# A cross-attention and FFN kernel on one core: norms of group 3 on ScalarE, first places a slot later, a reordered ramp

## What was changed

There are three parts. First, the ramp: the fillers multiply a tile of ones, written by DVE's first instruction, ten products instead of eight at the start; DVE takes the statistics of all four images of group 1 before the first scan; PE computes scores(0) ahead of `turn_m(0)` and turns `xn` of group 1 ahead of the spread for image 1, and ACT copies that turn ahead of slot 0 instead of behind decay(1). Second, `xn` of group 3 is made by ACT as an activation with scale and bias (`norm_last`), at the end of its slots 2 to 5; DVE makes the bias for the four images in one small operation in slot 2 (`nb_q`). Third, the first place of groups 2 and 3 goes from slots 5 and 9 to slots 6 and 10, where two places now stand one behind the other, and PE's `turn_am` of these groups goes behind `turn_o` in the slot.

```diff
-                if g == 2:
-                    pe.wait_ge(xn_late, GB)
-                else:
-                    pe.wait_ge(xn_ready, GB * g)
+                pe.wait_ge(xn_late if g == 2 else xn_last, GB)
...
-                    pe.matmul(pF[FB - 1][:, 0, 0:128], ident[:, :], ident[:, :], start=True, stop=True)
+                    pe.matmul(pF[FB - 1][:, 0, 0:128], ones[:, :], ones[:, :], start=True, stop=True)
+            pe.wait_ge(ones_ready, 1)
+            keep_busy(10)
             pe.wait_ge(ident_ready, 1)
-            keep_busy(8)
...
+            scores(0)
             pe.wait_ge(a_taken, 1)
             turn_m(0)
-            scores(0)
+            pe.wait_ge(xn_ready, 2 * GB)
+            pe.wait_ge(turned_out, 1)
+            turn_xn(GB, GB, pO)
             spread_never(1)
             spread_max(1, 0)
             spread_max(1, 1)
-            pe.wait_ge(xn_ready, 2 * GB)
-            pe.wait_ge(turned_out, 1)
-            turn_xn(GB, GB, pO)
...
-                if prepare and k == 1 and g > 0:
-                    turn_am(g + 1)
...
                     turn_o(n - 1)
+                if prepare and k == 1 and g > 0:
+                    turn_am(g + 1)
...
+            def norm_last(j):
+                n = 3 * GB + j
+                act.wait_ge(q_shift, 1)
+                act.wait_ge(turned, 5)
+                act.activation(xn[:, n % (2 * GB)], xs[:, n], ACT.Identity, bias=nb_q[:, j:j + 1],
+                               scale=rs_q[:, n:n + 1]).then_inc(xn_last, 1)
...
             take_m(0)
+            turn_out(5, qcT[:, 1, :, 0], pO[:, :])
...
-                if n == 0:
-                    turn_out(5, qcT[:, 1, :, 0], pO[:, :])
...
+                if 2 <= n < 2 + GB:
+                    norm_last(n - 2)
...
+            dve.memset(ones[:, :], 1.0).then_inc(ones_ready, 1)
...
-            q_span(GB, 2)
+            q_span(GB, GB)
             gate_scans(0)
-            q_span(GB + 2, 2)
...
-                if n >= 2:
-                    norm_q(n + 3 * GB - 2)
+                if n == 2:
+                    dve.wait_ge(q_rstd, B)
+                    dve.scalar_tensor_tensor(out=nb_q[:, :], in0=mv_q[:, 3 * GB:B, 0], scalar=-1.0,
+                                             in1=rs_q[:, 3 * GB:B], op0=ALU.mult, op1=ALU.mult).then_inc(q_shift, 1)
...
+            def places_of_slot(n):
+                if n % GB == 1:
+                    return ()
+                if n % GB == 2:
+                    return (n + LEAD - 1, n + LEAD)
+                return (n + LEAD,)
...
-                for i in (() if n == 1 else (GB, GB + 1) if n == 2 else (n + LEAD,)):
+                for i in places_of_slot(n):
                     place(i)
```

More of the change, by code:

```diff
@@ L85, in xattn_ffn @@
         ident = sb("ident", [128, 128])
+        ones = sb("ones", [128, 128])
         ident_neg = sb("ident_neg", [128, 128])
@@ L114, in xattn_ffn @@
         rs_q = sb("rs_q", [128, B])
+        nb_q = sb("nb_q", [128, GB])
         qcT = sb("qcT", [128, 2, GB, 2, S])
@@ L163, in xattn_ffn @@
         lns_ready = sem("lns_ready")
+        ones_ready = sem("ones_ready")
         ident_ready = sem("ident_ready")
@@ L179, in xattn_ffn @@
         xn_late = sem("xn_late")
+        q_shift = sem("q_shift")
+        xn_last = sem("xn_last")
         vals_ready = sem("vals_ready")
@@ L801, in norm_q @@
                 dve.wait_ge(q_stats, n + 1)
-                if n == 3 * GB:
-                    dve.wait_ge(turned, 5)
                 e = n % (2 * GB)
```

## The program it belongs to

```python
q = _layernorm(x); k = v = ctx
ifg = concat([q, k, v]); ig = ifg @ igate_w.T + igate_b; fg = ifg @ fgate_w.T + fgate_b
cs = cumsum(log_sigmoid(fg))
log_D = where(tril, cs[:, :, None] - cs[:, None, :], -inf) + ig[:, None, :]
m = max(log_D, axis=-1)
D = exp(log_D - m)
C = (q_h @ k_h.T / sqrt(16)) * D
h = (C / (maximum(abs(C.sum(-1)), exp(-m)) + EPS)) @ v_h
x = x + _layernorm(h) * ln_scale
y = _layernorm(x); y = concat([y, -y])
y = relu(s0 * y @ w0) * 2; y = relu(s1 * y @ w1) * 2; y = s2 * y @ w2
out = x + y
```

## Where the time went without the edit

| what | us |
|---|---|
| median of 3 runs (125.87 to 126.78) | 126.75 |
| the profiled execution's own time | 126.7 |
| its span, first to last instruction | 125.0 |
| PE busy in it | 107.9 (86%) |
| DVE busy | 99.0 (79%) |
| ACT busy | 74.6 (60%) |
| POOL busy | 73.6 (59%) |

### Its profile

The page is one execution under the profiler, slowest core; times in us unless marked ns, Lnnn a source line. Parts: engine busy times, 40 slices in busy tenths (PEclk is TensorE's granted clock), DMA queues, the critical chain, the costliest instruction groups (busy, mean ns, idle before and its releaser), DMA issues.

```text
span 125.0 us, 3345 instructions
## 1 busy us (share of the span) xinstructions
PE 107.9 (86%) x1135; PEld 79.7 (64%) x1135; DVE 99.0 (79%) x288; ACT 74.6 (60%) x175; POOL 73.6 (59%) x147
## 2 busy tenths in 40 slices
PE   4999998999948593999999789999999979879890
PEld 4887975866534452676768384765747649678770
DVE  5674588598999999787999889899899989752741
ACT  4035666877597496478477945782794282755240
POOL 5496578987988728897842889888051333350000
PEclk9999999999999999999999999999999999999998
DMA  3646156224986742884675296695500100101011
GB/s 78 180 107 191 37 157 168 42 57 52 202 139 127 143 93 53 157 138 75 131 126 100 42 176 115 144 168 97 121 0 5 42 0 5 42 0 42 5 42 42
DMA packets 13008, 11.38 MB, mean 91 GB/s; under 512 B 2096, under 2 KB 11456, under 8 KB 12992
## 3 DMA queue, kind: packets, MB, share of 16 engines
q0 software_dynamic: 1728, 6.29, 28.3%
q1 hardware_dynamic: 10128, 4.53, 14.5%
q10 hardware_dynamic: 1136, 0.35, 1.2%
HBM read 8.94 MB, written 1.25 MB: 82 GB/s over the span
## 4 chain that ended last, share of the span: by engine, by line
PE 59%; DVE 13%; issue 9%; ACT 9%; POOL 6%; DMA 2%; DVEq 0%; POOLq 0%; ACTq 0%
PE pF L508 18%; PE pS L418 8%; PE pO L432 5%; PE pF L486 4%; PE pF L403 4%; PE pO L439 3%; PE pG L373 2%; DMA xs<-in_x 2%; ACT oT L671 2%; PE pF L500 2%; DVE cmat L842 2%; POOL maxb L1076 2%; ACT dmat L664 2%; ACT dmat L648 2%; DVE x L904 2%
## 5 line engine op out<-in xcount | busy, mean ns | idle before, releaser
L508 PE MATMUL pF<-h,w 128*128 128x256 f16 x248 | 29.4, 273 | 0.0
L950 DVE SCALAR_TENSOR_TENSOR h<-pF,h 128x512 f16<-128x512 f32 x31 | 20.9, 684 | 8.2 <-ACT h L705 8.2
L705 ACT ACTIVATE h<-pF 128x512 f16<-128x512 f32 x31 | 17.5, 593 | 14.4 <-PE pF L508 14.4
L508 PEld LDWEIGHTS pF<-h,w 128*128 128x128 f16 x248 | 23.8, 98 | 2.7 <-issue 0.2
L842 DVE SCALAR_TENSOR_TENSOR cmat<-pS,dmat 128x1024 f32<-128x1024 f32 x15 | 18.2, 1215 | 0.3 <-PE pS L418 0.3
L418 PE MATMUL pS<-q_heads,qcT 64*128 64x512 f32 x64 | 18.1, 641 | 0.0
L1109 POOL TENSOR_TENSOR x2p<-x,x2p 128x128 f16<-128x128 f32 x16 | 8.5, 531 | 14.9 <-ACT x2p L685 14.9
L1076 POOL TENSOR_SCALAR_AFFINE_SELECT maxb<-aT 128x1024 f32<-128x1024 f32 x12 | 13.5, 1126 | 5.6 <-ACT em L629 5.6
L432 PEld LDWEIGHTS pO<-cmat,vals 128*32 128x32 f32 x256 | 6.2, 109 | 12.1 <-issue 6.5
L1081 POOL DMA_DIRECT2D maxb<-running_max x12 | 11.5, 960 | 3.6 <-POOL maxb L1076 3.6
L664 ACT ACTIVATE dmat<-maxb 128x1024 f32<-128x1024 f32 x12 | 12.8, 1066 | 1.2 <-DMA maxb<-running_max 1.2
(11 more groups left out here) (137 smaller groups left out, 211.1 us busy)
## 6 DMA issues: line engine op xcount, KB each, us to landing
maxb<-running_max POOLq DMA_DIRECT2D x12, 512.0 KB, 5.3
out<-outb SPq DMA_DIRECT2D x7, 128.0 KB, 1.8
xs<-in_x SPq DMA_DIRECT2D x3, 256.0 KB, 3.1
cs_in<-in_ctx SPq DMA_DIRECT2D x3, 256.0 KB, 3.9
q_heads<-qcT SPq DMA_DIRECT2D x24, 32.0 KB, 2.1
xs<-in_x SPq DMA_DIRECT2D x2, 128.0 KB, 3.2
cs_in<-in_ctx ACTq DMA_DIRECT2D x1, 256.0 KB, 3.6
k_in<-in_L_ffn_k SPq DMA_DIRECT2D x1, 256.0 KB, 3.7
```

The costliest lines, as they stand in the source:

```text
L508: last = pe.matmul(place, w1[:, k, columns], h1[:, k, part], start=(k == 0 and part == 0), stop=(k == FT - 1 and part == 1))
L705: act.activation(hidden(f, m, 0), ffn_place(f, m), ACT.Relu).then_inc(ffn_high, 1)
L950: dve.scalar_tensor_tensor(out=hidden(f, m, 1), in0=ffn_place(f, m), scalar=0.0, in1=hidden(f, m, 0), op0=ALU.max, op1=ALU.subtract).then_ ...
```

## On the chip

The kernel now needs 1.0% less time.

The changed kernel takes 126.14 us in the median of 20 runs (124.31 to 127.33), against 126.8 for the kernel before on the same chip. The ratio is 0.9895, with a 95% interval from 0.9851 to 0.9939: about 1.3 us faster. The two medians alone differ by 0.7. The profiled execution took 125.38 us with a span of 123.5, against 126.7 and 125.0. The ratios here leave out runs over 1.5% above the fastest of their kernel, which is why a ratio and two medians can differ.

What follows compares the result with a forecast made beforehand. It took PE's serial chain to bound the ramp, DVE 29.5 to 43.0 us, PE from 80.5, with stalls between. Terms -0.05 - 0.7 + 0.25 + 0.15 = -0.35 took 126.7 to 126.35 us; range 124.7 to 127.3.

Steps and rivals of the forecast that it cites:

- One sign of being wrong: Ramp: the prediction is wrong if the transposes of ctx of group 0 already take near 272 ns.
- +0.3 for gates(0): Ramp: ten filler products instead of eight end later, so gates(0) starts 0.3 us later; bounds 0 and +0.4.
- rival 1: Ramp: the clock rises sooner, max_row comes about 1.4 us earlier, total 124.95 us; chance 0.26.
- -0.35 for the idle time before gates(1): Ramp: ACT copies the turned xn ahead of decay(1), so PE's 0.35 us idle before gates(1) goes.
- The term of -0.7: Slots 3 to 5: of DVE's 1.0 us saved by moving norms, 0.7 arrives, ACT's later take_o(4) limiting; bounds 0 and -1.0.
- rival 2: Slots 3 and 4: ACT takes DVE's place as limit, all of the 0.7 goes, total 127.05 us; chance 0.14.
- The stall under the select: Slot 4: DVE's xn, lengthened 0.46 us under POOL's select, is saved, but the 0.46 might move to another row.
- 2.16 goes, late next is oT and then DVE's low part: Slot 6: PE's 2.16 us wait for x2p goes, but oT(5) and DVE's low part limit; nothing added to the earlier 0.7.
- +0.25 forecast: Slot 9: turn_am behind turn_o no longer fills PE's wait for oT(8), costing 0.25 us.
- -0.85 and a return to +0.15: Slots 10 and 11: PE gets on 0.85 us sooner, then waits 1.5 for x2p(7), net +0.15.
- 3: Rival: maxb(8) and maxb(12) land late, decided by a landing over 5.9 us, total 128.25 us; chance 0.08.
- 4: Rival: PE waits less for x2p in slots 10 and 11, up to 0.85 us kept, total 125.5; chance 0.12.

Runs made afterwards that it cites:

- e4: Kernel before plus the norms part and the places part (with turn_am), its old ramp kept; ratio 0.9874, median 124.71 us.
- e1: Kernel before plus the ramp part alone; ratio 1.0003, span 124.6 us.
- e9: Changed kernel without ACT's four norms of group 3, xn of group 1 turned in their place; ratio 0.9896 to before, fastest span 122.2 us.
- e5: Kernel before with DVE's scaling of w0 in slot 3 put behind image 1's residual and its statistics; ratio 0.9990.
- e7: Changed kernel with turn_am of group 3 back ahead of turn_x2 in slot 9; ratio 0.9893 to before, span 123.2 us.
- e3: Kernel before plus the places part alone (first places a slot later, turn_am behind turn_o); ratio 0.9967.
- e2: Kernel before plus the norms part alone (xn of group 3 from DVE to ACT); ratio 0.9916, span 123.2 us.
- e6: Changed kernel with POOL's memsets of vals ahead of its first q_scale; ratio 0.9867 to before, fastest span 122.6 us.
- e10: e8 plus a wait keeping POOL's memset of q_heads behind DVE's four norms of group 0; ratio 1.0014 to before.
- e11: e10 with the old ramp; ratio 1.0003 to before.
- e8: Changed kernel with the edits of e6 and e7 together; ratio 0.9819 to before, fastest span 122.3 us.
- e12: Kernel before with POOL's memset of vals early and its memset of q_heads waiting for the four norms; ratio 1.0116.

## Afterwards

### Why the prediction was right, and where not

The forecast was 126.35 us, a gain of 0.35; the ratio says 1.3. The median, 126.14, lies 0.2 from the forecast, and that closeness is luck: it lies between two groups of runs, near 124.5 and near 126.3 (last section), and the terms were off in both directions. The measured time lies in the range, but the likeliest class, within 1%, was missed by a little: the ratio is 1.05% under one, with an interval on both sides of that bound.

**Part 1, the ramp.** One sign of being wrong that the prediction names came true: the transposes of ctx of group 0 took 273 ns each. +0.3 for gates(0) was forecast and +0.47 measured (9.49 against 9.02), but for another reason. The clock rose sooner, as in rival 1, and the memset race took it back. That the early rise is no work of the new fillers is shown by e4: with the old ones the same transposes took 0.60 at 6.65, and gates(0) stood at 8.51. -0.35 for the idle time before gates(1) held: it is gone at 20.32. The step that failed is that DVE's second norms would be 0.4 late and otherwise unchanged. They start at 7.02 instead of e4's 6.85, behind copies that are late themselves, while the memset of `vals` stands at 7.33 instead of 7.30: a lead of 0.31 instead of 0.45 over it. Like with like, up to scores(2): where the rise is late, the new ramp gains 0.30 (e1 25.02, before 25.32); where it is early, it loses 0.52 through the caught norms (after 24.87, e4 24.35). In the whole the part is worth nothing, by e1 and by e4 against the full change.

**Part 2, the norms.** max_row was forecast ready near 41.8 and was ready at 41.63, in a slot that began 0.28 sooner. The term of -0.7 was mis-sized: slots 4 and 5 gained 1.28. What limited the forecast was ACT, with take_o(4) at 42.45 and the FFN at 43.9; they came at 41.75 and 42.98. I let slot 3's activation push everything behind it. But ACT idles before the gates' logarithms in slot 4, 0.62 before and 0.78 after, so that delay was absorbed, and only slot 4's own 0.48 could count; the other 0.26 is the earlier start. The step that failed here is the wait: I had PE in slot 5 waiting for ACT's oT, and that sign did not show. oT was ready at 42.10 and turned at 42.15, and PE's stop was the 1.11 for POOL's x2p at 41.40. e9 shows rival 2 wrong in slots 4 and 5: without the activations they take 10.79 against 10.82. What I had put at nothing, the activation of slot 2, costs 0.17 in slots 2 and 3.

**The stall under the select** (0.46 in slot 4) was priced as a saving that might move to another row. It did move: after has DVE's residual at 33.06, ahead of the select, and DVE then waits 0.86 for POOL in slot 4. By the Trainium skill (SBUF — State Buffer, Who interferes with whom) the order of issue decides which of two such instructions blocks. Here the traces agree as to the residual: 0.35 ahead of the select in e5, 1.18 behind it before. e5 also shows that the order won there is worth nothing by itself (0.9990), which the rule doesn't tell.

**Part 3, the places.** "2.16 goes, late next is oT and then DVE's low part" held in kind: 0.58 and 0.83 in slot 6, worth 0.26 in all. Slot 9: +0.25 forecast, +0.45 measured, of which e7 gives 0.32 back over the stretch. Slots 10 and 11: -0.69 and +0.62, where -0.85 and a return to +0.15 stood; the stop before x2p was 1.06, not 1.5. The second place of the slot makes it: its select and DMA issue start at 72.54 and 74.25, and x2p follows at 75.08. What the forecast missed is that moving turn_am behind turn_o is worth 1.1 in slot 5 without any help from the norms (e3, read from its rows): I saw its cost in slot 9, and in slot 5 only the wait for oT. Slot 7 has a stop of 0.43 for x2p, where the forecast had it just covered.

**Rivals.** 1 came half true: the clock rose sooner, but with the old ramp that is worth 0.97 up to scores(2) (24.35 in e4 against 25.32), where I had priced it at 1.4, and the caught norms took 0.52 of it. 2 is answered by e9. 3 did not occur: maxb landed in 5.2 us in the median, and ACT's only wait for it was 0.95 in slot 3. 4: x2p stopped PE by 0.45 less than I took, and of that the sum of slots 8 to 11, +0.38 against +0.40, shows nothing.

### What to carry to other kernels

An engine that waits for an operand is cured as well by putting ready work ahead of that wait as by making the operand sooner; price the two as one stop, not as two gains. Before giving work to another engine, look for that engine's own next wait behind the place: work ahead of it costs only what exceeds the wait. An edit that moves the start of a program by 0.1 to 0.9 us changes who is first at each meeting of DVE and POOL, so a gain in the ramp isn't a gain until the whole has been timed.

### What the runs showed of the hardware

**The clock falls again in some executions, and the kernels lose differently by it.** Each run lists its mean granted clock. The profiles of before and after show none of it in mid-kernel (0.996 and 1.00), but other runs stand at 0.97 to 0.986. Medians in us by mean granted clock, with the number of runs:

| kernel | at 0.99 and over | under 0.99 |
|---|---|---|
| before | 126.29 (38 runs) | 126.67 (31) |
| e5 | 126.17 (6) | 125.82 (6) |
| e2 | 125.05 (6) | 128.35 (6) |
| e3 | 125.62 (6) | 126.24 (6) |
| after | 124.50 (8) | 126.30 (12) |
| e6 | 124.38 (3) | 127.01 (3) |
| e7 | 124.97 (4) | 125.25 (2) |
| e10 | 125.17 (2) | 127.82 (10) |

Runs with a fall stand 0.4 us higher in before and 1.8 in after. Two profiles with the fall in slot 4 point to a reason. The one is e6, above, with the new order. The other is e1, with the order of before; its row of granted clock and its timeline of PE:

```profile
PEclk9999999999995899999999999999999999999999
```

```profile
38.13 0.67 PE L375 MATMUL pG<-qcT,wq 128*32 128x128 f32 x8
...
39.59 1.91 PE L420 MATMUL pS<-q_heads,qcT 64*128 64x512 f32 x4
...
42.67 0.46 PE L383 MATMUL pG<-ident_neg,cumf 128*128 128x128 f32 x2 [0.34 <-DVE max_row L828]
```

In e1 slot 4 takes 6.48 instead of 5.43, and slot 5 takes 5.61 instead of 6.67: PE had a stop for a_row there anyway, and its slow matmuls fill it. In e6 slot 4 loses 1.34, and slot 5 takes 5.36 against 5.37: the stop for a_row has been tuned away, and nothing is given back. Slot 5 takes 5.37 in e10 and e11 too, whose falls also begin in slot 4.

That this holds for the 12 runs of after, of which none with a fall was profiled, is argued and not shown, and not all of the table fits it. e2, which still has the stop for a_row, pays 3.3, and e7, which hasn't, 0.3 in two runs. Nor does the mean tell where a fall lies: in the profiles of e8 and e9 it is in the ramp (from 10.0 and 8.7 us on), and in e12, with the old order, in slot 6, where slots 6 and 7 take 13.80 instead of 12.25 and give nothing back. The reading would also say why the median moved by 0.7 us and the runs at 0.99 and over by 1.8. What decides whether the clock falls isn't settled: after and e6 have the same stops ahead of it.

**A write-only operation of POOL holds DVE as a select does.** A memset of 1.02 us made a pair of norms last 1.41 instead of 0.60, and one of 1.88 made it 2.24. In both the pair had started 0.3 ahead of the memset, and e7, with 0.26, took 1.36. With a lead of 0.44 to 0.45 it kept its 0.60 in seven kernels (before and e1 to e6), and took 1.49 in one, e9, with 0.45 as well. It is the second norm that is held, in after from 7.39 to 8.43, 0.08 beyond the memset. In e9 the second norm started 0.19 ahead of the memset, as in the seven, and was held all the same. So a short lead lost each time (three of three), but a longer one doesn't decide by itself; what else does, the trace doesn't show. The Trainium skill (SBUF — State Buffer, Who interferes with whom) tells of a lock between DVE and GpSimd that lasts for the whole instruction; the end of the norms with the memset agrees.

**A DVE operation that starts during a POOL DMA issue can last until the next POOL instruction is over**, 2.24 to 2.26 us instead of 0.33 to 0.40 (e10 to e12 against the other eleven). The start against the issue is the same to 0.002 us in held and free ones (0.283 and 0.285 held, 0.282 to 0.284 free). Unheld, the operation would have ended ahead of the select, so the select alone can't be what first held it; that it is the issue is argued.
